# A wavelet, mixer and quantised feed-forward tower: the order of the first half's norm, the weight transposes and the quantiser's maximum

## The edit

- First norm. The first half's moments stand ahead of the second half's strip sums, and its centring and normalising ahead of the second half's softmax. Rows 0 to 3 of the first half are normalised by ScalarE and 4 to 7 by VectorE (before, all eight by ScalarE); of the second half ScalarE takes six and VectorE two (before, four each). The groups of rows are transposed in another order, and the warming matmuls ahead of them are 2 instead of 10.
- Weights. Only the gate and up blocks are turned ahead of gate-up; the first sixteen are copied out between the two halves' second norms. The down blocks and their scales are turned behind gate-up, through other banks, and the clamp of the down weights stands behind unit 8 of gate-up.
- Quantiser. The spread of the input's maximum thus has only 11 warming matmuls ahead of it on TensorE, and 12 instead of 16 stand ahead of the second spread.
- Small steps: the coefficients move earlier, two small VectorE groups stand inside the band weights, the weight scales of the three kinds are computed in one instruction each.

```diff
         wu_i = raw.take([P, TILES, C], i16, 2)
-        wdn_i = raw.take([P, CH, TILES * P], i16, 2)
         wg_q = wg_f[:, 0:TILES // 2, :].rearrange("p t c -> p (t c)").bitcast(bf16).rearrange("p (t c) -> p t c", t=TILES)
...
         act = early.take([P, NU, BLK])
+        wdn_i = early.take([P, CH, TILES * P], i16, 2)
         amax = sb("amax", [P, NU // 2])
...
         act_q = middle.take([P, NU, BLK], bf16, 2)
-        WARM_NORM, WARM_PROJECT, WARM_FFN, WARM_DOWN, WARM_SCALE = 10, 4, 14, 16, 3
+        WARM_NORM, WARM_PROJECT, WARM_FFN, WARM_DOWN, WARM_SCALE = 2, 4, 11, 12, 3
         NPAIR = HALVES * R // 2
...
+        def wqT_bank(g):
+            return (own(0, 0), own(0, 1), own(0, 2), bank[7], bank[2])[g]
+        DN_BANK = bank[3]
...
-        GROUPS = ((0, 1), (1, 0))
+        GROUPS = ((1, 0), (0, 1))
...
         LAST_ACT_ROWS = 5
-        ACT_ROWS = (R, R // 2)
+        ACT_ROWS = (R // 2, R - 2)
+        XN_FIRST = (0, ACT_ROWS[0])
+        LATE_FIRST = (0, R - ACT_ROWS[0])
+        XN_ALL, LATE_ALL = sum(ACT_ROWS), HALVES * R - sum(ACT_ROWS)
         POOL_PAIRS = (0, 1, 2, 3)
...
+        CLAMP_UNIT = 8
...
                 seq.mark(nc.gpsimd.memset(level_scale[:, k:k + 1], scale))
+            seq.mark(nc.gpsimd.memset(wabs[:, 2, CH:TILES], 1.0))
             seq.link(nc.gpsimd.memset(restart[:, :], 1.0))
...
             pool.wait_ge(bias_in, 16)
-            pool.wait_ge(hT_ready, 1)
+            pool.wait_ge(stats_ready, 1)
             bias = bias_rows[:, 0:C]
...
             for half in range(HALVES):
-                pool.wait_ge(xn_ready, half * R + ACT_ROWS[half])
-                if half:
-                    pool.wait_ge(xn_late_ready, R - ACT_ROWS[1])
+                pool.wait_ge(xn_ready, XN_FIRST[half] + ACT_ROWS[half])
+                pool.wait_ge(xn_late_ready, LATE_FIRST[half] + R - ACT_ROWS[half])
                 add_bias(half)
...
-            def ffn_weights_transposed():
-                for n in range(36):
+            def ffn_weights_transposed(groups):
+                for n in range(8 * groups[0], min(8 * groups[-1] + 8, 36)):
                     kind, t, c = n // 12, n // 2 % 6, n % 2
...
                         pe.wait_ge(mix_added, R // 2)
-                    if n == 32:
-                        pe.wait_ge(wqT_ready, 1)
                     if kind < 2:
...
                         src = wdn_q[:, c, t * P:(t + 1) * P]
-                    dst = own(0, n // 8 % 4)[:, :].bitcast(bf16)[:, (n % 8) * P:(n % 8 + 1) * P]
+                    dst = wqT_bank(n // 8)[:, :].bitcast(bf16)[:, (n % 8) * P:(n % 8 + 1) * P]
                     last = transpose(dst, src, ident16[:, :])
...
+            def down_scales_spread():
                 pe.wait_ge(diag_ready, 1)
-                pe.wait_ge(wqT_ready, 2)
                 for c in range(CH):
-                    last = nc.tensor.matmul(own(0, 1)[:, c * P:(c + 1) * P], ones[:, :], diag[:, c, :],
+                    last = nc.tensor.matmul(DN_BANK[:, c * P:(c + 1) * P], ones[:, :], diag[:, c, :],
                                             start=True, stop=True)
...
                         if r >= ACT_ROWS[half]:
-                            pe.wait_ge(xn_late_ready, r - ACT_ROWS[half] + 1)
+                            pe.wait_ge(xn_late_ready, LATE_FIRST[half] + r - ACT_ROWS[half] + 1)
                         else:
-                            pe.wait_ge(xn_ready, half * R + r + 1)
+                            pe.wait_ge(xn_ready, XN_FIRST[half] + r + 1)
                         last = transpose(own(half, 2 * g + c)[:, i * P:(i + 1) * P],
...
                 if k == 0:
-                    pe.wait_ge(wqT_ready, 6)
+                    pe.wait_ge(wqT_ready, 3)
                 if k == 1:
...
             logits(1)
-            pe.wait_ge(stats_ready, 1)
             keep_warm(WARM_NORM, own(0, 3))
...
             projections(0)
-            mix_direct(0, (0, 1))
+            mix_direct(0, (0, 1, 2))
+            keep_warm(WARM_PROJECT, own(1, 3))
             xn_transposed(1, GROUPS[1][0])
-            mix_direct(0, (2,))
+            mix_direct(0, (3,))
             xn_transposed(1, GROUPS[1][1])
-            mix_direct(0, (3,))
             projections(1)
...
             mix_state(1, range(R // 2))
-            ffn_weights_transposed()
+            ffn_weights_transposed((0, 1, 2))
             pe.wait_ge(xmax_ready, 1)
...
                     gate_up(u)
-            keep_warm(WARM_DOWN, bank[7])
+            pe.wait_ge(silu_ready, NU - 2)
+            pe.wait_ge(up_out, len(POOL_UNITS))
+            pe.wait_ge(xqT_ready, NBLK - 1)
+            ffn_weights_transposed((3, 4))
+            down_scales_spread()
+            keep_warm(WARM_DOWN, bank[6])
             pe.wait_ge(atop_ready, 1)
             spread(bank[6][:, 0:P], atop[:, 0:1]).then_inc(atops_psum, 1)
+            pe.wait_ge(wqT_ready, 6)
             keep_warm(WARM_SCALE, bank[7])
...
                     nc.scalar.activation(wqT[:, 8 * g:8 * g + n, :].rearrange("p n q -> p (n q)"),
-                                         own(0, g % 4)[:, :].bitcast(bf16)[:, 0:n * P], ACT.Copy).then_inc(wqT_ready, 1)
-                if 4 in groups:
-                    sc.wait_ge(dn_psum, 1)
-                    nc.scalar.activation(dn_row[:, :], own(0, 1)[:, 0:C], ACT.Copy).then_inc(wqT_ready, 1)
+                                         wqT_bank(g)[:, :].bitcast(bf16)[:, 0:n * P], ACT.Copy).then_inc(wqT_ready, 1)
+            def down_scales_out():
+                sc.wait_ge(dn_psum, 1)
+                nc.scalar.activation(dn_row[:, :], DN_BANK[:, 0:C], ACT.Copy).then_inc(wqT_ready, 1)
...
-            def xn_out(half):
-                for m, g in enumerate(GROUPS[half]):
+            def xn_out(half, parts):
+                for m in parts:
+                    g = GROUPS[half][m]
                     for c in range(CH):
...
             bands_out(0, range(4))
+            coefficients()
             bands_out(1, (0,))
...
             bands_out(1, (3,))
-            coefficients()
             sc.wait_ge(consts, 1)
             inverse_std(0, 0)
+            normalise(0, 0, range(ACT_ROWS[0] - 1))
             softmax_exp(1)
+            normalise(0, 0, (ACT_ROWS[0] - 1,))
+            xn_out(0, (0,))
             scale_vertical(1, (2, 1))
-            normalise(0, 0, range(2))
+            xn_out(0, (1,))
             scale_vertical(1, (0,))
-            normalise(0, 0, range(2, R))
-            xn_out(0)
             softplus(0)
             inverse_std(0, 1)
-            normalise(0, 1, range(ACT_ROWS[1]))
+            normalise(0, 1, range(R // 2))
             decays(0)
-            xn_out(1)
+            normalise(0, 1, range(R // 2, ACT_ROWS[1]))
+            xn_out(1, (0, 1))
             softplus(1)
...
             normalise(1, 0, range(R))
+            ffn_weights_out((0, 1))
             inverse_std(1, 1)
             normalise(1, 1, range(LAST_ACT_ROWS))
+            ffn_weights_out((2,))
             nc.scalar.preload_act_table_set("silu_and_others")
-            ffn_weights_out(range(5))
...
+            ffn_weights_out((3, 4))
+            down_scales_out()
             sc.wait_ge(ainv_ready, 1)
...
+                (rate, clip_scales)[half]()
                 dve.wait_ge(ez_ready, half + 1)
...
-            def small_coefficients():
+            def rate():
...
+            def clip_scales():
...
                 seq.wait(step)
-                for kind, n in ((0, TILES), (1, TILES), (2, CH)):
-                    step = seq.mark(ts(wscale[:, kind, 0:n], wabs[:, kind, 0:n], 1.0 / QMAX, None, ALU.mult))
-                seq.wait(step)
-                for kind, n in ((0, TILES), (1, TILES), (2, CH)):
-                    last = nc.vector.reciprocal(winv[:, kind, 0:n], wscale[:, kind, 0:n])
-                last.then_inc(winv_ready, 1)
+                seq.link(ts(wscale[:, :, :], wabs[:, :, :], 1.0 / QMAX, None, ALU.mult))
+                nc.vector.reciprocal(winv[:, :, :], wscale[:, :, :]).then_inc(winv_ready, 1)
                 for c in range(CH):
...
             synthesise_level(0, 0)
-            own_strips(1)
             for n in range(R // 2):
                 moments(0, 0, n)
-            small_coefficients()
+            own_strips(1)
+            centre(0, 0)
+            normalise_rows(0, 0, range(ACT_ROWS[0], R))
             shifted_logits(1)
-            centre(0, 0)
             dve.wait_ge(haar_out, 2)
...
             centre(0, 1)
-            normalise_rows(0, 1, range(ACT_ROWS[1], R))
             log_decay(0)
             state_input(0)
+            normalise_rows(0, 1, range(ACT_ROWS[1], R))
             state(0)
...
             clamp_weights(1)
-            clamp_weights(2)
-            add_mix(1, (0,))
             centre(1, 0)
-            add_mix(1, (1, 2, 3))
-            dve.wait_ge(xn_ready, sum(ACT_ROWS) + R)
+            add_mix(1, range(R // 2))
+            dve.wait_ge(xn_ready, XN_ALL + R)
```

(7 more changed lines are left out.)

## The computation

```python
# 1. three-level Haar transform; each level's detail bands weighted by a softmax over
#    their dot products with Wd; the coarsest by a sigmoid; inverse transform -> h
for (h, v, d), (Wd, bd) in zip(reversed(details), det_params):
    w = softmax(stack([h, v, d]).reshape(B, -1) @ Wd + bd)
    rec = _idwt2(rec, h * w[:, 0], v * w[:, 1], d * w[:, 2])
# 2. h = h + mixer(layernorm(h)), a scan along the 256 rows
delta = softplus(x @ Wdelta + bdelta)
A_log_cum = clip(cumsum(delta * A_log, axis=1), -20, 20)
B_shift = delta * (x @ Wb + bb) * exp(-shifted(A_log_cum))
out = (exp(A_log_cum) * cumsum(B_shift, axis=1)) @ Wc + bc + x @ Wd + bd
# 3. h = h + ffn(layernorm(h)); 256 -> 704 -> 256
xq = act_fake_quant(x)          # scale from max |x| over the whole tensor
hid = act_fake_quant(silu(xq @ wq(w_gate).T) * (xq @ wq(w_up).T))
out = hid @ wq(w_down).T        # wq: one scale for each row of the weight
```

## Where the time went without the edit

| | before |
|---|---|
| median time | 149.18 us (149.13 to 149.22, 2 runs) |
| the profiled execution: its own time | 149.07 us |
| the profiled execution: span | 147.3 us |
| TensorE busy | 112.7 us (77%) |
| VectorE busy | 123.2 us (84%) |
| ScalarE busy | 80.1 us (54%) |
| GpSimd busy | 32.6 us (22%) |
| the chain that ended last | VectorE 43%, TensorE 24%, ScalarE 17%, issue 10%, DMA 3% |

### One profiled run, no edit

How to read it: one execution, slowest core, us unless ns; L and a number is a source line. 1 busy time by engine, 2 the same in 40 slices (tenths; PEclk the granted TensorE clock), 3 DMA queues, 4 the chain that set the end, 5 groups by cost and what they waited for, 6 DMA issues and landing times.

```text
span 147.3 us, 1949 instructions
## 1 busy us (share of the span) xinstructions
PE 112.7 (77%) x660; PEld 74.6 (51%) x660; DVE 123.2 (84%) x254; ACT 80.1 (54%) x152; POOL 32.6 (22%) x46
## 2 busy tenths in 40 slices
PE   0659989965789999999992007949999998798810
PEld 0659869952253686488881004425535333564500
DVE  0799789968999599999999991089989898999991
ACT  3204235221991874669416799149999970994000
POOL 6300000000000003910670000003655760006710
PEclk9999999998777999999999855799999999999996
DMA  3999800000000000000000000000000000001276
GB/s 100 384 389 375 366 35 0 0 0 0 0 0 2 4 0 0 0 0 0 4 0 0 2 0 0 0 0 0 4 0 0 0 2 0 4 0 71 93 223 182
DMA packets 3035, 8.26 MB, mean 56 GB/s; under 512 B 466, under 2 KB 722, under 8 KB 2898
## 3 DMA queue, kind: packets, MB, share of 16 engines
q1 hardware_dynamic: 2738, 7.62, 14.5%
q10 hardware_dynamic: 288, 0.52, 0.9%
HBM read 6.05 MB, written 2.10 MB: 55 GB/s over the span
## 4 chain that ended last, share of the span: by engine, by line
DVE 43%; PE 24%; ACT 17%; issue 10%; DMA 3%; POOL 1%; DVEq 0%; ACTq 0%; POOLq 0%
ACT early L783 7%; PE bank L470 6%; PE bank L410 4%; PE bank L415 4%; DVE middle L1226 4%; PE bank L440 4%; DVE state_mem L1233 4%; DVE wabs L1039 3%; DVE amax L1199 3%; DVE raw L1258 3%; DMA early<-in_x 3%; ACT raw L888 3%; ACT state_mem L881 2%; DVE h L1100 2%; PE bank L613 2%
## 5 line engine op out<-in xcount | busy, mean ns | idle before, releaser
L397 POOL TENSOR_TENSOR early<-raw,state_mem 128x512 f32<-128x512 f32 x10 | 13.0, 1299 | 31.5 <-ACT raw L888 31.5
L613 PE MATMUL bank<-state_mem,wqT 128*128 128x512 bf16 x80 | 18.4, 379 | 0.7 <-DVE state_mem L1189 0.6
L415 PE MATMUL bank<-restart,ident 128*128 128x512 bf16 x50 | 15.3, 464 | 1.7 <-DVE stats L1002 1.7
L881 ACT ACTIVATE state_mem<-bank,gscale 128x512 f32<-128x512 f32 x22 | 15.1, 747 | 1.2 <-PE bank L613 1.0
L783 ACT ACTIVATE early<-h,nmr,rstd 128x256 f32<-128x256 f32 x25 | 12.8, 587 | 3.8 <-DVE nmr L1010 3.8
L557 PE MATMUL bank<-mixer_w,early 128*128 128x256 f32 x64 | 14.7, 382 | 0.0
L626 PE MATMUL bank<-wqT,middle 128*128 128x256 bf16 (+1 forms) x96 | 12.8, 274 | 2.4 <-DVE middle L1226 2.4
L1199 DVE TENSOR_REDUCE amax<-early 128x1 f32<-128x1024 f32 x11 | 13.3, 1212 | 0.4 <-POOL early L397 0.3
L557 PEld LDWEIGHTS bank<-mixer_w,early 128*128 128x128 f32 x64 | 11.8, 190 | 2.6 <-issue 1.1
L613 PEld LDWEIGHTS bank<-state_mem,wqT 128*128 128x128 bf16 x80 | 7.4, 98 | 10.0 <-DVE early L1207 1.1
L386 POOL TENSOR_TENSOR bias_rows<-bias_rows 128x256 f32<-128x256 f32 x1 | 0.7, 725 | 52.4 <-DVE state_mem L1092 52.4
(11 more groups left out here) (148 smaller groups left out, 230.3 us busy)
## 6 DMA issues: line engine op xcount, KB each, us to landing
out<-early SPq DMA_DIRECT2D x7, 256.0 KB, 2.8
early<-in_x SPq DMA_DIRECT2D x1, 1024.0 KB, 9.1
wT<-in_dot_weights SPq DMA_DIRECT2D x1, 784.0 KB, 7.1
raw<-in_gate_rows SPq DMA_DIRECT2D x1, 768.0 KB, 11.3
raw<-in_up_rows SPq DMA_DIRECT2D x1, 768.0 KB, 12.5
raw<-in_down_rows SPq DMA_DIRECT2D x1, 768.0 KB, 13.8
early<-in_x ACTq DMA_DIRECT2D x2, 256.0 KB, 4.9
early<-in_x SPq DMA_DIRECT2D x2, 256.0 KB, 4.7
```

Source lines behind the costliest of these rows:

```text
L397: nc.gpsimd.tensor_tensor(act[:, u, :], up_s[:, m % UPS, :], silu[:, u % SIL, :], ALU.mult).then_inc(pool_act_ready, 1)
L415: nc.tensor.matmul(into[:, :], ident16[:, :], restart[:, 0:PAIR // 2].bitcast(bf16), start=True, stop=True)
L613: last = nc.tensor.matmul(dst[:, :], w, xqT[:, k, c, :], start=(c == 0), stop=(c == CH - 1))
L881: nc.scalar.activation(silu[:, u % SIL, :], bank[2 * (u % 3)][:, :], ACT.Silu, scale=gscale[:, 0, t:t + 1]).then_inc(silu_ready, 1)
```

## A guess before measuring

No engine was taken as saturated: one chain hopping between VectorE, ScalarE and TensorE sets the end, so moved waits were priced. -3 -6.2 -0.9 +0.8 +0.8 gave about -8.5 us: 140.7 us, range 138.4 to 143.4.

## Timing with the edit

| | before | after |
|---|---|---|
| median time | 148.69 us (147.27 to 150.1, 10 runs) | 140.55 us (138.26 to 141.4, 11 runs) |
| the profiled execution: its own time | 149.07 us | 139.49 us |
| the profiled execution: span | 147.3 us | 137.4 us |
| VectorE busy | 123.2 us (84%) | 122.6 us (89%) |
| TensorE busy | 112.7 us (77%) | 109.4 us (80%) |

VectorE's busy time hardly changes: what went is waiting. The chain that ended last now runs 65% on VectorE (43% before) and 10% on TensorE (24% before).

What follows compares the result with a forecast made beforehand.

Steps and rivals of the forecast that it cites:

- The first spread: VectorE's 6.74 us wait for the first maximum's spread: about 6 us go as TensorE's queue moves away; -6.2 in the sum.
- The norms and the state: First norm: projections about 6 us earlier, first half's state 2.5 to 3.5 us sooner; -3 in the sum.
- this row work: First norm: whatever the earlier row work adds was to be taken off the state's gain; no size given.
- The down clamp: Ahead of the first spread: the down clamp, half of a 1.78 us pair, leaves this path; -0.9 in the sum.
- The two weight copies ahead of the last inverse deviation: Second region: two copies, 1.7 us, now precede the last inverse deviation, costing perhaps 0.8 us of wait.
- The clamp put inside gate-up: Third region: the clamp returns inside gate-up and costs about 0.8 us of nearly full VectorE.
- The tail: Down transposes replace four of sixteen warming matmuls, 3.63 us, while VectorE finishes its maxima: near zero.
- way to slower: Gate-up: less warming keeps TensorE's clock low, 80 matmuls take 38 us, not 24.4; end near 154 us; slower 0.02.
- the first region: First norm to the last moments of the second norm: moments fill VectorE's gap, rows are shared; -3 in the sum.
- the second: Second region, the larger: the path to the first maximum's spread; -6.2 and -0.9, against +0.8 for two weight copies.

Runs made afterwards that it cites:

- run 14: Not a label of a run: the words say that TensorE had to run 14 warming matmuls ahead of the first spread in the kernel before.

## Afterwards

### Why the prediction was right, and which of its terms were mis-sized

The main cause of the gain is the first quantiser's spread. Before, the maximum was ready at 88.87 us and VectorE waited 6.74 us, because TensorE, in order, had first to turn the last down weights (which waited for ScalarE's copies), spread their scales and run 14 warming matmuls. After, the wait is 0.42 us. With the weights' part alone put back (blocks, scales and clamp ahead of gate-up, 14 and 16 warming matmuls) the wait was 7.63 us and the kernel took 146.31 us, a ratio of 0.985 (0.978 to 0.991) to the kernel before against 0.938 (0.932 to 0.945) for the whole change. With the order of the norms alone put back it took 140.12 us, no more than the 140.55 us of after; the two ratios (0.946 and 0.938) have overlapping intervals. What the norms are worth in the time is therefore not shown; their stages in the traces are read below. Nor was it run whether it would do to let the warming run ahead of the maximum and leave the weights where they were.

The forecast was a sum of -3, -6.2, -0.9, +0.8 and +0.8 us, 140.7 us; the measured median is 140.55 us. Term by term:

- The first spread, -6.2 us, from taking TensorE's queue out of the wait: right, the wait fell by 6.32 us. With the 14 warming matmuls alone taken out of the kernel before, the wait fell by 4.16 us: two thirds of it were warming.
- The norms and the state, -3 us, from earlier projections and two waits of VectorE, 1.33 and 1.68 us, that go: the mechanism was right (the projections begin 6.28 us earlier, VectorE no longer waits), the size was not. The reordering itself shortens the stage to the first state from 7.77 to 6.32 us, so 1.45 us. The term was read from a wait of 1.68 us for softplus in one profile; in two other profiles with the same order that wait was 0.49 and 0.50 us. The profile of before had fallen on a granted clock of 0.83 in this stretch, 0.97 and 0.98 in the others. Moving the moments into the 1.33 us gap brought nothing that shows: the second half's first moments end at 48.43 and 47.78 us with the new order and at 48.42, 48.61 and 48.33 us with the old (in one execution with the new order, 50.26 us). The four rows that VectorE now normalises ahead of them take 1.38 us, about what the gap was; the forecast had named this row work and given it no price.
- A gain that the sum lacked made up for it: the stage with the weight scales fell from 6.72 to 5.70 us. GpSimd's sum of the bias rows, which the diff moves ahead of the state, lets its long adds end sooner, and VectorE's scale instruction lasts only 0.29 us. With that sum alone put back it lasted 1.08 us, until the adds ended, and the stage 0.77 us more.
- The down clamp, taken out of the path as half of a 1.78 us pair, -0.9 us: 0.47 us. Half of the pair was the wrong price, for the two were not alike: the clamp that stays lasts 1.31 us after. It starts at 71.22 us, while GpSimd adds until 72.11 us; what moved was the shorter of the two.
- The two weight copies ahead of the last inverse deviation, +0.8 us: nothing. They end at 78.50 us, and the deviation is done at 78.93 us, while VectorE reduces the first half until 79.04 us. The stage fell by 0.21 us.
- The clamp put inside gate-up, +0.8 us: nothing where the clock was full. It lasts 0.56 us at 99.44 us, and the stage from the first product to the second maximum is 23.92 us with it (norms put back) as without it (before). VectorE has idle time around there anyway (0.47 us waiting for ScalarE just ahead of the clamp), and the clamp was made up for by the second maximum.
- The tail, where the down transposes take the place of warming matmuls, about zero: right. The wait for the second spread is 0.42 us in both kernels.

The way to slower that the forecast named, a lower clock through gate-up and a time near 154 us, showed in small. In the profiled execution of after, TensorE's granted clock fell soon after the rounding began, and the first eight gate-up matmuls took 2.79 us; with the norms put back, with the same 11 warming matmuls ahead of the spread, they took 1.89 us. Stretches of 2 us (length; busy time and, in brackets, instructions of TensorE, its weight loads, VectorE, ScalarE and GpSimd; granted clock; DMA share; GB/s) of after, then the eight matmuls and stretches of the kernel with the norms put back:

```profile
84.00:86.00 2.00, 0.97 (x4) 0.35 (x4) 1.47 (x5) 0.89 (x1) 0.00 (x0) 1.00 0.00 0
86.00:88.00 2.00, 1.09 (x9) 0.84 (x10) 1.01 (x4) 0.86 (x2) 0.00 (x0) 0.59 0.00 0
88.00:90.00 2.00, 2.00 (x6) 0.75 (x7) 1.36 (x4) 0.69 (x1) 0.00 (x0) 0.55 0.00 0
90.00:92.00 2.00, 2.00 (x17) 1.15 (x16) 1.97 (x4) 1.62 (x3) 0.25 (x1) 1.00 0.00 0
```

```profile
89.85 1.89 PE L624 MATMUL bank<-state_mem,wqT 128*128 128x512 bf16 x8 [0.56 <-DVE state_mem L1211]
```

```profile
86.00:88.00 2.00, 0.97 (x4) 0.35 (x4) 1.44 (x6) 0.82 (x2) 0.00 (x0) 1.00 0.00 0
88.00:90.00 2.00, 0.78 (x9) 0.58 (x10) 1.39 (x5) 1.14 (x2) 0.00 (x0) 1.00 0.00 0
90.00:92.00 2.00, 2.00 (x16) 1.11 (x15) 1.92 (x5) 1.35 (x3) 0.00 (x0) 1.00 0.00 0
```

That cost after 0.97 and 0.33 us in two stages, 1.3 us and not the 14 us of that way to slower (38 us of matmuls where 24.4 us pass), since the clock was full again by 90 us. With the 14 warming matmuls taken out of the kernel before it stayed at 0.50 until past 98 us and cost 2.7 us in the same two stages. The Trainium skill, page "TensorE: Matmul & The Clock Gate", section "Part 1: The HAM clock gate (the "warmup" mystery)", gives 1.2 GHz as the clock of an idle or cold TensorE; the 0.50 of that run, behind 10.91 us in which TensorE waited for copies, agrees.

So the total came out right partly because errors balanced: the first region was worth about 2.5 us by the stages (1.45 and 1.02), not 3, the costs set against the second did not come, and 1.3 us of clock that the sum did not hold did. Added up, the stages give 8.2 us of gain, the medians 8.14. The spans of the two profiled executions lie 9.9 us apart; the 1.7 us between are the longer softplus wait of the execution of before (1.19 us) and a start that took 0.55 us more.

### What to carry to other kernels

Work that TensorE could do later, warming included, must not stand in its queue ahead of the one small matmul that everything waits for: here a wait of 6.74 us fell to 0.42 by moving work, with three warming matmuls fewer and busy times almost unchanged. Place warming where the awaited value is still being made, and not after it. Before a wait of one profile is priced, ask whether the clock of that execution made it: the same program up to that point waited 1.68 and 0.49 us.

### What the runs showed of the hardware that was not expected

- A VectorE scale instruction over 18 columns lasted 0.29 or 1.08 us, by how long the GpSimd add beside it still ran. Reductions did not stretch: in after, of two over 1024 columns the one at 95.31 us had a GpSimd product beside it for 0.87 us and lasted 1.22 us, the one at 97.10 us had none and lasted 1.21 us.
- With the same 11 warming matmuls ahead of the spread, the granted clock stayed at 1.00 into gate-up in two executions (with the norms put back, and with the bias sum put back) and fell to 0.55 for some 4 us in the profiled one of after. Why it fell in one and not in the others stays open.
